# Attention shares turned by five transposing DMAs a step instead of by TensorE

## The edit

Five transposing DMAs a step turn all tiles: number 0 turns ap_rest, numbers 1 to 4 two images of ap_rows each. TensorE's share transposes (turn) and the copies out of PSUM (aT_keep) are gone, and so are their semaphores. ap_rest is padded to 128 columns a tile. The value product waits on the DMA that brings its tiles, and ScalarE waits for all five before it overwrites the shares. The turning of v through PSUM stays.

```diff
             total = sb("total", [P, NT], F32, two)
             rtotal = sb("rtotal", [P, NT], F32, two)
 
-            ap_rest = sb("ap_rest", [P, PAIRS, 3, TOK], F16, two)
+            ap_rest = sb("ap_rest", [P, PAIRS, P], F16, two)
             ap_rows = sb("ap_rows", [P, G, NJ, P], F16, two)
-            aT_memory = sb("aT", [P, PAIRS + 1, 8 * P], F16, two)
-            aT = aT_memory[0:3 * TOK, :, :]
+            aT = sb("aT", [P, PAIRS + 1, 8 * P], F16, two)
             y_memory = sb("y", [P, H * 2 * GT], F16, two)
             y = y_memory[0:L, :].rearrange("l (h s t) -> l h s t", h=H, s=2)
 
...
             shares = sem("shares")
             share_hi = sem("share_hi")
             share_lo = sem("share_lo")
-            turned = sem("turned")
-            aT_moved = [sem(f"aT_moved{n}") for n in range(2)]
-            aT_act = sem("aT_act")
-            aT_dve = sem("aT_dve")
+            aT_moved = [sem(f"aT_moved{n}") for n in range(PAIRS + 1)]
             pv = sem("pv")
             y_hi = sem("y_hi")
             y_lo = sem("y_lo")
...
             def share_tiles(n, parts):
 
                 w = SEGS[n][2]
-                if n == NJ:
-                    return ap_rest[:, :, parts, 0:w]
-                return ap_rows[:, :, n, 0:3 * TOK].rearrange("p i (s k) -> p i s k", s=3)[:, :, parts, 0:w]
+                rows = ap_rest[:, :, 0:3 * TOK] if n == NJ else ap_rows[:, :, n, 0:3 * TOK]
+                return rows.rearrange("p i (s k) -> p i s k", s=3)[:, :, parts, 0:w]
 
             def per_tile(t, n):
                 _, m, w, tile = SEGS[n]
...
 
                 def turn_shares(g):
 
-                    for n in range(2):
-                        sp.wait_ge(share_hi, g + 1)
-                        sp.wait_ge(share_lo, g + 1)
+                    sp.wait_ge(share_hi, g + 1)
+                    sp.wait_ge(share_lo, g + 1)
+                    for n in range(PAIRS + 1):
                         if not early(g, 1):
-                            sp.wait_ge(pv, G * (g - 1) + 6 + 2 * n)
-                        sp.dma_start_transpose(aT_memory[:, 3 + n, :].rearrange("k (q r) -> k q r", r=P),
-                                               ap_rows[:, 4 + 2 * n:6 + 2 * n, :, :].rearrange("p i j k -> p (i j k)")).then_inc(aT_moved[n], 16)
+                            sp.wait_ge(pv, G * g if n == 0 else G * (g - 1) + 2 * n)
+                        rows = ap_rest[:, :, :] if n == 0 else ap_rows[:, 2 * n - 2:2 * n, :, :].rearrange("p i j k -> p (i j) k")
+                        tiles = PAIRS if n == 0 else 2 * NJ
+                        sp.dma_start_transpose(aT[:, n, 0:tiles * P].rearrange("k (q r) -> k q r", r=P),
+                                               rows.rearrange("p q k -> p (q k)")).then_inc(aT_moved[n], 16)
 
                 def step(g, has_values, has_out, has_q):
                     if has_q:
...
                     if k == SCORES - 1:
                         mm.then_inc(scores, 1)
 
-                def turn(g, n):
-
-                    if n == 0:
-                        pe.wait_ge(share_hi, g + 1)
-                        pe.wait_ge(share_lo, g + 1)
-                    if n == 1:
-                        pe.wait_ge(v_kept, g + 1)
-                    if n >= 2:
-                        pe.wait_ge(*aT_kept(g, n - 2))
-                    elif n == 0 and not early(g, 1):
-                        pe.wait_ge(*aT_kept(g - 1, 2))
-                    bank = ps[0:3 * TOK, 4 + n % 2, :].bitcast(F16)
-                    tiles = [ap_rest[:, q, :, :].rearrange("p s k -> p (s k)") for q in range(PAIRS)] if n == 0 else \
-                        [ap_rows[:, 2 * (n - 1) + b, j, 0:3 * TOK] for b in range(2) for j in range(NJ)]
-                    for q, tile in enumerate(tiles):
-                        mm = pe.transpose(bank[:, q * P:(q + 1) * P], tile, ident16[:, :])
-                    mm.then_inc(turned, 1)
-
                 def values(g, i, last):
 
                     n = 1 + i // 2
                     if i == 0:
                         pe.wait_ge(v_kept, g + 1)
-                        pe.wait_ge(*aT_kept(g, 0))
+                        pe.wait_ge(aT_moved[0], 16 * (g + 1))
                         if not early(g, 1):
                             pe.wait_ge(y_rest_lo, g)
                     if i % 2 == 0:
-                        pe.wait_ge(*aT_kept(g, n))
+                        pe.wait_ge(aT_moved[n], 16 * (g + 1))
                     if i == 1:
                         pe.wait_ge(masked, g + (1 if last else 2))
                     if i > 1 or not early(g, 1):
                         pe.wait_ge(y_lo, G * g + i - 1)
                     b = i % 2
                     pe.matmul(ps[0:L, Y_BANKS[b], :].rearrange("p (h j t) -> p j h t", j=NJ, t=T8), v[:, i, :],
-                              aT[:, n, b * NJ * P:(b + 1) * NJ * P], start=True, stop=True)
+                              aT[0:3 * TOK, n, b * NJ * P:(b + 1) * NJ * P], start=True, stop=True)
                     pe.matmul(ps[0:L, 7, :].rearrange("p (h i t) -> p h i t", i=G, t=REST)[:, :, i, :], v[:, i, :],
-                              aT[:, 0, (i // 2) * P + b * (P // 2):(i // 2) * P + (b + 1) * (P // 2)],
+                              aT[0:3 * TOK, 0, (i // 2) * P + b * (P // 2):(i // 2) * P + (b + 1) * (P // 2)],
                               start=True, stop=True).then_inc(pv, 1)
 
                 def v_turn(g):
                     if not early(g, 1):
-                        pe.wait_ge(*aT_kept(g - 1, 1))
+                        pe.wait_ge(v_kept, g)
                     bank = ps[0:3 * TOK, 5, :].bitcast(F16)
                     for i in range(G):
                         mm = pe.transpose(bank[:, i * L:(i + 1) * L], kst[:, i, :, :].rearrange("p s k -> p (s k)"), ident16[0:L, 0:L])
...
                         if s + 3 >= 1:
                             pe.wait_ge(relu_done, s + 3)
                         else:
-                            pe.wait_ge(aT_act, 2 * GROUPS)
-                            pe.wait_ge(aT_dve, GROUPS)
+                            pe.wait_ge(v_kept, GROUPS)
                         project(s + 3, GATE_BANK, wgT).then_inc(gate_psum, 1)
                     if s in LATE_OUTS:
                         late_out(*LATE_OUTS[s])
...
                         if has_q:
                             q_chunk(g + 1, c, not early(g, 3))
 
-                    if has_values:
-                        turn(g - 1, 0)
-                        turn(g - 1, 1)
                     q(0)
-                    if has_values:
-                        turn(g - 1, 2)
                     q(1)
                     for i in range(G):
                         if has_values:
...
                         for copy in range(2):
                             ins = nc.scalar.activation(kst[:, :, copy, :].rearrange("p i (r w) -> p i r w", w=GRID), k_psum(c), ACT.Identity, bias=kbias[:, 0:1])
                         ins.then_inc(q_hi, 1)
-
-                def aT_keep(g, n):
-                    act.wait_ge(turned, 3 * g + n + 1)
-                    width = PAIRS * P if n == 0 else 8 * P
-                    nc.scalar.copy(aT[:, n, 0:width], ps[0:3 * TOK, 4 + n % 2, :].bitcast(F16)[:, 0:width]).then_inc(aT_act, 1)
 
                 def y_high(g, i):
                     act.wait_ge(pv, G * g + i + 1)
...
                             act.wait_ge(shares, g + 1)
                             act.wait_ge(ap_zero, 2)
                             if not early(g, 1):
-                                act.wait_ge(turned, 3 * g)
-                                act.wait_ge(aT_moved[0], 16 * g)
-                                act.wait_ge(aT_moved[1], 16 * g)
+                                for n in range(PAIRS + 1):
+                                    act.wait_ge(aT_moved[n], 16 * g)
                         for n in segs:
                             _, m, w, _ = SEGS[n]
                             ins = nc.scalar.copy(share_tiles(n, slice(0, 3, 2)), seg(a, n).unsqueeze(2).to_broadcast([P, m, 2, w]))
                         if segs[-1] == NJ:
                             ins.then_inc(share_hi, 1)
 
-                    if has_values:
-                        aT_keep(g - 1, 0)
                     q(0)
-                    if has_values:
-                        aT_keep(g - 1, 2)
                     q(1)
                     for i in range(G):
                         if has_values:
...
                         nc.scalar.activation(ffn[n], ffn[n], ACT.Identity, bias=magic[:, 0:1], scale=wscale[:, n:n + 1]).then_inc(w_rounded, 1)
 
                 pipeline(step, first)
-                aT_keep(GROUPS - 1, 0)
-                aT_keep(GROUPS - 1, 2)
                 for i in range(G):
                     y_high(GROUPS - 1, i)
                 y_high_rest(GROUPS - 1)
...
                             q_low(g + 1, c)
 
                     add_mask(g)
-                    if has_values:
-                        aT_keep(g - 1, 1)
```

(8 more changed lines are left out.)

## The computation

```python
h = tok(x, L0_tok_W)                                     # 64 x 36 x 256
n = layernorm(h)
Wdkv = n @ latent_w + latent_b                           # keys and values, 72 wide
q = einsum('btc,hcl->bhtl', n, Wd_w) + Wd_b[None, :, None, :]
scores = einsum('bhtl,bsl->bhts', q, Wdkv) / sqrt(d_head)
scores = where(causal, scores, -inf)
attn = softmax(scores, axis=-1)                          # the shares
y = einsum('bhts,bsl->bhtl', attn, Wdkv)
h = h + transpose(y, (0, 2, 1, 3)).reshape(b, t, h * 72) @ out_w + out_b
h = h + ffn(layernorm(h))                                # square(relu(x @ gate)) * (x @ up), @ down
```

## Baseline

| | before |
|---|---|
| time, median of 3 runs (lowest to highest) | 417.99 us (417.69 to 418.82) |
| profiled execution, its own time | 418.33 us |
| its span | 416.5 us |
| TensorE matmul busy | 322.6 us (77%) |
| VectorE busy | 308.0 us (74%) |
| ScalarE busy | 255.3 us (61%) |
| transposing DMAs | 16 in all, median 4.4 us from issue to landing |
| ScalarE copies to aT | 16, median 799 ns |
| VectorE copies to aT | 8, median 692 ns |

### One profiled run, no edit

How to read it: one execution, slowest core, us unless ns; L and a number is a source line. 1 busy time by engine, 2 the same in 40 slices (tenths; PEclk the granted TensorE clock), 3 DMA queues, 4 the chain that set the end, 5 groups by cost and what they waited for, 6 DMA issues and landing times.

```text
span 416.5 us, 8577 instructions
## 1 busy us (share of the span) xinstructions
PE 322.6 (77%) x3153; PEld 244.1 (59%) x3153; DVE 308.0 (74%) x755; ACT 255.3 (61%) x441; POOL 168.4 (40%) x214
## 2 busy tenths in 40 slices
PE   0799979385939678897998989775949986776974
PEld 0699979254628465775767577653626554443542
DVE  2278977665988888777787978868544999998782
ACT  2165557637473837576384758637645578788785
POOL 1776876330311203011120301115406468888572
PEclk9999989777786959999999999996779999999899
DMA  8958600022223347372834636260254000000001
GB/s 298 349 127 303 229 2 0 2 66 65 61 68 66 104 135 142 106 175 82 169 110 139 148 108 176 84 163 0 63 117 129 2 15 25 27 25 28 25 28 63
DMA packets 50313, 41.89 MB, mean 101 GB/s; under 512 B 24672, under 2 KB 49504, under 8 KB 49760
## 3 DMA queue, kind: packets, MB, share of 16 engines
q1 hardware_dynamic: 49984, 41.25, 35.0%
q10 hardware_dynamic: 288, 0.10, 0.2%
HBM read 13.55 MB, written 2.36 MB: 38 GB/s over the span
## 4 chain that ended last, share of the span: by engine, by line
PE 25%; DVE 19%; ACT 13%; DMA 7%; issue 6%; SPq 6%; POOL 3%; ACTq 0%; DVEq 0%; POOLq 0%
PE ps L758 8%; SPq L709 6%; DMA z_memory<-y 5%; PE ps L836 4%; DVE qt_memory L1264 3%; PE ps L886 3%; PE ps L783 3%; ACT ap_rows L1107 2%; DVE total L1215 2%; PE ps L916 2%; ACT qt_memory L1071 2%; DVE hmax L1267 2%; PE ps L820 2%; DVE y L1248 2%; DVE qp L1165 2%
## 5 line engine op out<-in xcount | busy, mean ns | idle before, releaser
L836 PE MATMUL ps<-z_memory,ow_hi 128*128 128x288 f16 x288 | 65.9, 293 | 3.3 <-DMA z_memory<-y 3.2
L1421 POOL TENSOR_TENSOR e<-s,top 128x64 f32<-128x64 f32 (+4 forms) x40 | 18.5, 496 | 120.4 <-DVE top L1208 120.4
L1014 ACT ACTIVATE qp<-ps,qbias 128x288 f16<-128x288 f32 x72 | 36.1, 501 | 28.0 <-PE ps L758 27.6
L1394 POOL TENSOR_TENSOR xnT_lo<-xnT_hi 128x1024 f32<-128x1024 f32 x18 | 34.1, 1893 | 41.3 <-ACT xnT_hi L1050 36.9
L1248 DVE TENSOR_TENSOR y<-ps,y 72x512 f16<-72x512 f32 x56 | 37.7, 674 | 14.3 <-ACT y L1033 14.2
L758 PE MATMUL ps<-xnT_hi,wq_hi 128*128 128x288 f16 x144 | 44.4, 308 | 4.6 <-DVE qp L1165 2.3
L783 PE MATMUL ps<-kst,qt_memory 72*128 72x8 f16 (+3 forms) x768 | 30.4, 174 | 20.7 <-DVE qt_memory L1179 20.7
L758 PE MATMUL ps<-xnT_lo,wq_hi 128*128 128x288 f16 x144 | 43.8, 304 | 0.0
L758 PE MATMUL ps<-xnT_hi,wq_lo 128*128 128x288 f16 x144 | 43.7, 304 | 0.0
L1165 DVE SCALAR_TENSOR_TENSOR qp<-ps,qbias,qp 128x288 f16<-128x288 f32 x72 | 36.6, 509 | 8.7 <-ACT qp L1014 8.2
L783 PEld LDWEIGHTS ps<-kst,qt_memory 72*128 72x128 f16 x768 | 27.9, 99 | 24.9 <-issue 22.9
(11 more groups left out here) (167 smaller groups left out, 895.9 us busy)
## 6 DMA issues: line engine op xcount, KB each, us to landing
qT_memory<-qp SPq DMA_DIRECT2D x72, 144.0 KB
z_memory<-y SPq DMA_DIRECT2D x63, 144.0 KB
xr<-in_x_dram SPq DMA_DIRECT2D x2, 2304.0 KB, 11.7
xr<-in_x_dram SPq DMA_DIRECT2D x2, 1152.0 KB, 8.7
out_dram<-h SPq DMA_DIRECT2D x18, 128.0 KB, 1.7
z_memory<-qT_memory SPq DMA_DIRECT2D x9, 144.0 KB
wd<-in_L_attn_Wd_w_dram SPq DMA_DIRECT2D x2, 576.0 KB
z_memory<-in_L_attn_out_w_dram SPq DMA_DIRECT2D x9, 128.0 KB
```

The source lines that it names most:

```text
L836: mm = pe.matmul(ps[:, out_bank(g, m), 0:GT], w[:, c, m * P:(m + 1) * P], z[:, g % 2, c, part, :], start=(n == 0), stop=(n == 3 * LC - 1))
L1014: nc.scalar.activation(qp[:, c, 0, :].rearrange("p (r w) -> p r w", w=GRID), by_row(ps[:, Q_BANKS[c % 2], 0:GT]), ACT.Identity, bias=qbias ...
L1394: pool.tensor_tensor(square[:, s % 2, :], relu[:, s % 2, :], relu[:, s % 2, :], ALU.mult).then_inc(square_done, 1)
```

## Timing with the edit

Run time went up by 7.5%.

The changed kernel took 449.99 us (median of 4 runs, 447.03 to 452.01) against 418.40 us for the kernel before (median of 4, 417.69 to 419.65). The ratio is 1.0746, with a 95% interval of 1.0667 to 1.0824: slower by 31.6 us. The profiled execution took 452.01 us, with a span of 450.1 us.

A forecast was written before the change was run, and what follows sets the result against it. No engine is full: the attention loop of TensorE, VectorE and ScalarE handing work on, plus z moves and transposes, sets the step. 418 + 25.5 for waits + 7 for the clock gives about 450 us, 8 in 10 between 435 and 467.

The forecast's parts named there:

- Place in the queue plus landing: Attention steps: the second transposing DMA lands some 5.7 us after the sync queue is free, the first product 3.5 us later.
- What comes back in the gap: Attention steps: softmax work of ScalarE and VectorE moves into the gap, leaving 3 us lost per steady step.
- The clock: TensorE after the wait in the attention steps: stretches at granted clock 0.50, an estimated 1 us a step, 7 in all.
- First, last step and tail: Attention waits: 1.5 us lost in the first step, 4 in the last without q chunks, 5 more behind the last.
- The other side: Attention: stall hidden in scores and mask time, 1.5 us of TensorE saved in each of eight steps, 407 us; faster 0.04.

## Looking back

### Why the prediction was right, and which of its terms were off

**The main cause.** The kernel got slower by 31.6 us because the first value product of each step now waits for two transposing DMAs, and these stand behind nine moves of y (the z moves) on one queue that works in order; the wait then lowers TensorE's clock. Over the five steady steps the first product comes 7.7 us after the last share is written, where it came after 4.4 us when TensorE turned these tiles. Counted from the time at which the queue is free, it is 5.4 and 2.4 us. The y that the next z moves carry is ready only when the products are through, so each step hands its delay on to the next. With the products reading a fixed tile that waits for no DMA the kernel took 415.7 us instead of 450.0, with every transposing DMA still made. With the first two tiles turned by TensorE again it took 421.4 us. With most of the z moves left out it took 426.0 us, and a step came back from 28.9 to 24.0 us.

**Place in the queue plus landing.** The prediction put the first product 5.7 us after the z moves' last issue, from 1.6 us an issue and 4.2 us to landing. Measured: 5.1 to 5.8 us in the steady steps, from 1.3 us or so for the issue of the small one and 3.5 to 4.3 us to landing of the large one behind it (the median of all large ones is 3.4 us). This step held, both parts a little shorter than taken, and it carries the result.

**What comes back in the gap.** The prediction counted 3.4 us a step for the wait and took 3, since some softmax work would move into the gap. The later first product costs 3.0 us (5.4 less 2.4). From the first product to the z moves it is 15.5 us in the kernel before (average of the steady steps) and 14.9 us in the steps of the kernels with a filled gap in which the clock stayed up, so 0.6 us came back there. That leaves 2.4 us where 3 were taken. The reason was another one than softmax work. In the kernel before, ScalarE's first copy of y in a step had to wait for the z moves before it to land, 0.3 to 1.4 us in the steady steps and 0.8 on average (the row has the last step too; in all, times, longest):

```profile
ACT y L1033 <- DMA z_memory<-y: 5.5, 6, 1.7
```

In the changed kernel the first product comes so late that this wait is gone.

**The clock.** This term was sized too low: an estimated 1 us a step. The stretch from the first product to the z moves takes 17.0 us on average in the changed kernel, against 14.9 us with the clock held up in a filled gap, so the low clock costs about 2.1 us of a steady step, twice the estimate. Less the 0.6 us above that leaves 1.5 us, and with the 3.0 us of the wait 4.5 of the measured 4.7 us. In one steady step the granted clock is 0.50, the lower of its two levels, for over 4 us behind a gap of 4.09 us. With 11 matmuls a step that nobody uses set into the gap, the kernel took 443.7 against 450.0 us. That is 6.3 us and not five times 2.1, since the first product came 0.4 us later on average than without them, and in one of the five steps the clock fell all the same.

**First, last step and tail.** The first step was given 1.5 us and 1 for the clock; it lost 3.2, and it is the clock that cost most of that. Its first product came no later than before, but behind 1.57 us of idle time and at the low clock. The product in the timeline of the changed kernel, then in that of the kernel before:

```profile
133.04 0.61 PE L793 MATMUL ps<-aT,v 108*72 108x512 f16 x1 [1.57 <-DMA aT<-ap_rows]
```

```profile
133.03 0.38 PE L820 MATMUL ps<-aT,v 108*72 108x512 f16 x1
```

The window behind it in both, in the same order (the granted clock is the third figure from the end):

```profile
133.00:135.00 2.00, 1.96 (x9) 1.25 (x10) 0.65 (x1) 0.58 (x1) 1.00 (x3) 0.50 0.99 185
```

```profile
133.00:135.00 2.00, 2.00 (x17) 1.37 (x16) 1.87 (x6) 2.00 (x5) 1.22 (x4) 1.00 0.27 71
```

From the first product to the z moves it took 17.2 us instead of 14.6; with 11 matmuls in the gap it took 15.3 and with 17 14.5. The last step, without q chunks, was given 4 us and 1 for the clock; it lost 2.2, less than half. Its first product came 5.2 us after the start of the transposes instead of 1.9, so 3.3 us later, and the way from there to the z moves was 1.0 us shorter (19.1 against 20.1 us). The clock was low in this stretch before too (0.55 and 0.60 from 279 to 283 us), so little more was left to lose by it. What gave the 1.0 us back was not tested. Behind the last step 5 us were forecast and 5.1 measured; TensorE waited there 10.1 us for the z moves and two transposes, where before it waited 3.3 us, for the DMA of the fifth product.

**The sum.** 20 us for five steady steps became 23.4, and 12.5 us for the others became 10.5. The errors went opposite ways, and within a steady step too: it was given 3 us for the wait and 1 for the clock and lost about 2.4 and 2.1. That the total of 450 us agrees so well with the measured 449.99 is luck.

**The other side.** The strongest way to a faster kernel was that the wait lies in time which the scores and the mask need anyway. That nearly holds where the z moves are out of the way: there TensorE waits 0.71 us. It fails here mainly because of the 2.3 us on average between the last share and the first transpose. The gain of 11 us from the 1.5 us a step that TensorE saves did not show either: with products that wait for no DMA the kernel was 2.8 us faster (415.7 against 418.5), and there waits for the z moves to land had taken over (ScalarE 8.7 us in all, TensorE 7.8).

### What to carry to other kernels

A transpose by DMA takes work off the engines, but it starts only when its queue is free. The first product came 4.4 us after the last share when TensorE turned its tiles, 4.9 us when the DMAs did and started at once, and 7.7 us when they stood behind nine moves. Ask, for the first tile that is used, when its DMA can start and what stands ahead. Later tiles of a pipelined loop cost less: with three of the five by DMA, where the kernel before had two, it took 3 us more in all, most of it at the end. Moving the traffic ahead to another queue did not help here: the transposes then ran beside it and landed later, and the issues held up ScalarE. And count a gap of TensorE with the clock behind it: behind a gap of 4.09 us TensorE ran at half clock for more than 4 us.

### What was not expected of the hardware

Transposing DMAs slow down beside other traffic: with nine moves of 144 KB issued beside them from ScalarE's queue the small one landed after 6.7 us, with the same moves ahead of it on its own queue after 4.4 us, and the issue of the four large ones took 9.5 us instead of 5.6. The DMA issues of the step with a single z move show the small one, alone:

```profile
aT<-ap_rest SPq DMA_TRANSPOSE x1, 2.4
```

So part of the latency in the changed kernel is also z traffic still under way. On the first product this part is small: with a single z move it comes 4.8 us after the start of the transposes, and 5.4 us in the changed kernel. The late start costs more, 2.2 us a step, and the low clock 2.1.
